# Graph attention on one core: sums over quadrants made by VectorE in place of TensorE's fold products

## The chip, the cores and the metric

The kernel runs on one core of a Trainium2 chip. The metric is the device time of one execution in microseconds (us). Five engines work side by side and meet only at semaphores: TensorE (PE: matrix products; PEld: its weight loads), VectorE (DVE), ScalarE (ACT), GpSimd (POOL) and SyncE (SP), which issues most DMAs. SBUF and PSUM have 128 partitions; 32 neighbouring partitions are called a quadrant here.

## The reference

One layer of attention over 16 graphs of 1024 nodes with 512 features. Rows of x are normalised and cut at zero, three weights make query, key and value, the exponential of the scores is weighted by a sparse adjacency, and each row is divided by its sum.

```python
def _L0_gnn_ref(x, adj, Wq_w, Wq_b, Wk_w, Wk_b, Wv_w, Wv_b):
    query = jnp.einsum('bnd,od->bno', x, Wq_w) + Wq_b
    keyt = jnp.einsum('bnd,od->bno', x, Wk_w) + Wk_b
    value = jnp.einsum('bnd,od->bno', x, Wv_w) + Wv_b
    weight = jnp.einsum('bqd,bkd->bqk', query, keyt)
    weight = adj * jnp.exp(weight)
    weight = weight / jnp.sum(weight, axis=2, keepdims=True)
    return jnp.einsum('bqk,bkd->bqd', weight, value)

h = jnp.maximum(_layernorm(x, axis=-1), 0.0)      # eps 1e-5
x = x + _L0_gnn_ref(h, adj, ...)                  # x (16, 1024, 512), adj (16, 1024, 1024), all fp32
```

## The kernel before

Query and key weights are multiplied once into one matrix mT, so a graph needs u = h mT, the values v = h wv, the scores u h, and the weighted sums. Every operand of a product is held as a high and a low part, and `product` (L717 to L719) issues three matmuls of 128x512 for one exact one: high by high, high by low, low by high.

A graph is one pass of a loop on every engine (15 in a loop, the last written out). TensorE's order within it: eight value tiles V (banks 3, 0, 1, 2 of `work` in turn), eight blocks of uT in the same banks, and 16 units. A unit u (half u // 8 of the queries, key tile u % 8) is a block of twelve scores products into bank u % 2 and, three units later (LAG), a block of twelve products that add the unit into the weighted sums, four output tiles in the four banks of `o_ps`. A half takes eight units; the second half's first weighted sum overwrites o_ps, and waits for each output tile of the first to be out (out_ready).

Between scores and weighted sum a unit goes through ScalarE (exp into e_sb, L412), VectorE (times the transposed adjacency, prob, L641), ScalarE (high part pT_hi, L415) and VectorE (low part pT_lo, L648). VectorE also transposes the adjacency tile of the unit after next (L586), splits u and v into parts (L626, L619), makes the key bias terms (L525), and, for the next graph, the row statistics (L475), transposes of normalised x (L555) and low parts hT_lo (L563). GpSimd adds the probabilities of a half up into prob_sum (L325) and adds the value bias to the loaded residual res (L331). After the last unit of a half VectorE adds up each quadrant's rows (`quadrant_sums`, L593, L596), and `results` takes reciprocals of the row sums (L606) and adds the four scaled output tiles to res (L613).

A row of x lies in pieces on the same place of the four quadrants, so several sums need the four quadrants added up: the key bias s, the mean and variance of a row, and the row sums. Before, each is one TensorE product in fp32 with `fold`, a matrix of ones where two partitions have the same place in their quadrants: `fold_means` and `fold_variances` (L723) after the scores of units 3 and 5, into bank 2 of work; the key bias fold (L807) after uT block 2, into bank 0 of o_ps; `row_sums` (L756) after the scores of unit 10 and before the last weighted sum, into bank 2. VectorE then reads the sums, the same in every quadrant, out of PSUM. As bank 2 holds row sums until `results` has read them, value tile 3 waits for the first v_lo.

Of the kernel before, what the change touches and what calls it, by code (L numbers as in the profile page):

```python
# [26 lines left out]
def adjacency_attention_kernel(nc, x, adj, wq, bq, wk, bk, wv, bv, out):  # L27
    ALU = mybir.AluOpType
    ACT = mybir.ActivationFunctionType
    AX = mybir.AxisListType  # L30
# [3 lines left out]
    EPS = 1e-5  # L34
    B, N, D = x.shape
    BANK = 512
    TILES = N // P
# [5 lines left out]
    SQ = 32  # L43
    QUADS = P // SQ
    RING = 4
    LAG = 3
    assert D == BANK and HALVES == 2 and TPH == CH == QUADS == 4 and B % 2 == 0

# [5 lines left out]

    U_BANK = [(3, 0, 1, 2)[g % 4] for g in range(GROUPS)]
    V_BANK = U_BANK
    SUM_BANK = 2
    MEAN_AT, VAR_AT = 64, 128

    WV_BANK = (0, 1, 2, 0)  # L60
# [10 lines left out]
    with ExitStack() as ctx:  # L71
        def sb(name, shape, dt=F32):
            return ctx.enter_context(nc.sbuf_tensor(name, shape, dt))

        def sem(name):
            return ctx.enter_context(nc.semaphore(name))
# [43 lines left out]
        s_col = sb("s_col", [P, TILES])  # L120
        quad_sum = sb("quad_sum", [P, TILES * QUADS // 2])
        row_inv = sb("row_inv", [P, TILES])

        wk_in = adj_in[:, 0].rearrange("p (c e) q -> p c (e q)", c=CH)
        wq_in = adj_in[:, 1].rearrange("p (c e) q -> p c (e q)", c=CH)
# [31 lines left out]
        wvT_done = sem("wvT_done")  # L157
        mean_done = sem("mean_done")
        var_done = sem("var_done")
        s_done = sem("s_done")  # L160
        uT_done = sem("uT_done")
        v_done = sem("v_done")
        scores_done = sem("scores_done")
        row_sums_done = sem("row_sums_done")
        o_done = sem("o_done")

        bk_rows_ready = sem("bk_rows_ready")
# [26 lines left out]
        sumT_done = sem("sumT_done")  # L194
        quad_sum_ready = sem("quad_sum_ready")
        row_inv_ready = sem("row_inv_ready")
        out_ready = sem("out_ready")

        def summed(b, u):
# [4 lines left out]
        def norm_no(b, half=None):  # L204

            return b + HALVES if half is None else half + 1
# [265 lines left out]
        def _(dve):  # L472
            def row_stats(blocks):
                for n in blocks:
                    dve.bn_stats(stats[:, n], xn[:, n]).then_inc(stats_done, 1)  # L475

            def mean_sums(b, half=None):
                blocks = norm_blocks(half)
                dve.wait_ge(stats_done, BLOCKS * b + blocks.stop)
                dve.reduce_sum(block_sum[:, blocks], means[:, blocks], axis=AX.X).then_inc(mean_sum_ready, 1)  # L480

            def deviations(b, bank, half=None):

                step = [4 * (norm_no(b, half) - 1)]

                def then_wait(ins):
                    step[0] = step[0] + 1
                    ins.then_inc(var_step_done, 1)
                    dve.wait_ge(var_step_done, step[0])

                parts = 2 * QUADS
                blocks = norm_blocks(half)
                count = blocks.stop - blocks.start

                dve.wait_ge(mean_done, norm_no(b, half))
                then_wait(dve.tensor_scalar(minus_mean[:, blocks], bank[:, MEAN_AT + blocks.start:MEAN_AT + blocks.stop],
                                            -1.0 / parts, None, ALU.mult))
                then_wait(dve.tensor_tensor(dev[:, blocks], means[:, blocks],
                                            minus_mean[:, blocks].unsqueeze(2).broadcast_to([P, count, 2]), ALU.add))
                then_wait(dve.scalar_tensor_tensor(out=dev_sq[:, blocks], in0=dev[:, blocks], scalar=float(D // parts),  # L500
                                                   in1=dev[:, blocks], op0=ALU.mult, op1=ALU.mult))
                then_wait(dve.tensor_tensor(dev_sq[:, blocks], dev_sq[:, blocks], squares[:, blocks], ALU.add))
                dve.reduce_sum(block_sum[:, blocks], dev_sq[:, blocks], axis=AX.X).then_inc(var_sum_ready, 1)

            def variance(b, bank, half=None):
                blocks = norm_blocks(half)
                dve.wait_ge(var_done, norm_no(b, half))
                dve.tensor_scalar(var_eps[:, blocks], bank[:, VAR_AT + blocks.start:VAR_AT + blocks.stop],
                                  1.0 / D, EPS, ALU.mult, ALU.add).then_inc(var_ready, 1)

            def normalise(blocks):

# [15 lines left out]

            def key_bias(b):

                dve.wait_ge(s_done, b + 1)
                sums = o_ps[:, 0, 0:BLOCKS].rearrange("p (i a) -> p i a", a=QUADS)
                for a in range(QUADS):
                    rows = slice(a * SQ, (a + 1) * SQ)
                    last = dve.tensor_scalar(s_col[rows, :], sums[rows, :, a], bqk[rows, 0:1], None, ALU.add)
                last.then_inc(s_ready, 1)

            def transpose_xn(b, g):
# [57 lines left out]
                dve.reduce_sum(quad_sum[:, :], spare[:, :].rearrange("p (n c) -> p n c", c=SQ), axis=AX.X  # L596
                               ).then_inc(quad_sum_ready, 1)

            def results(b, half):
                dve.wait_ge(row_sums_done, HALVES * b + half + 1)  # L600
                sums = work[:, SUM_BANK, half * TPH * QUADS:(half + 1) * TPH * QUADS].rearrange(
                    "p (m a) -> p m a", a=QUADS)
                for a in range(QUADS):

                    rows = slice(a * SQ, (a + 1) * SQ)
                    last = dve.reciprocal(row_inv[rows, half * TPH:(half + 1) * TPH], sums[rows, :, a])  # L606
                last.then_inc(row_inv_ready, 1)
                dve.wait_ge(row_inv_ready, HALVES * b + half + 1)
                for m in range(TPH):
                    n = half * TPH + m  # L610
                    dve.wait_ge(res_bv_ready, TILES * b + n + 1)
                    dve.wait_ge(o_done, TILES * b + n + 1)
                    dve.scalar_tensor_tensor(out=res[:, m], in0=o_ps[:, m], scalar=row_inv[:, n:n + 1],  # L613
                                             in1=res[:, m], op0=ALU.mult, op1=ALU.add).then_inc(out_ready, 1)

            def graph(b, following):
# [21 lines left out]
                for u in range(UNITS):  # L638
# [11 lines left out]
                    if following:  # L650

                        if u == 0:
                            mean_sums(b + 1)
                        if u == 3:
                            deviations(b + 1, work[:, SUM_BANK])
                        if u == 5:
                            variance(b + 1, work[:, SUM_BANK])
                        if u >= UNITS - CH:
                            hidden_lo(b + 1, u - (UNITS - CH))
                    if u == TILES:  # L660
                        quadrant_sums(b, 0)
                    if u == TILES + LAG - 1:
                        results(b, 0)
                if following:

                    dve.wait_ge(hT_lo_ready, GROUPS * (b + 1) + CH)
                quadrant_sums(b, 1)
                if following:
                    hidden_half(b + 1, 1)
                results(b, 1)  # L670

            def wvT_low(e):
                dve.wait_ge(wvT_hi_ready, e + 1)
# [40 lines left out]
        def _(pe):  # L714
# [34 lines left out]
                                   hT_hi[:, c, queries], hT_lo[:, c, queries], c == 0, c == CH - 1)  # L749
                last.then_inc(scores_done, 1)  # L750

            def row_sums(b, half):

                pe.wait_ge(quad_sum_ready, HALVES * b + half + 1)
                at = half * TPH * QUADS
                pe.matmul(work[:, SUM_BANK, at:at + TPH * QUADS], fold[:, :], quad_sum[:, :],  # L756
                          start=True, stop=True).then_inc(row_sums_done, 1)

            def weighted_sum(b, u):

                half, i = divmod(u, TILES)
# [11 lines left out]
            def graph(b, following):  # L773

                for i in range(TILES):
                    if i % TPH == 0:

                        pe.wait_ge(hT_lo_ready, GROUPS * b + CH * (i // TPH + 1))
                    if i == 3:

                        pe.wait_ge(v_lo_ready, TILES * b + 1)
                    elif i >= 4:
                        pe.wait_ge(v_lo_ready, TILES * b + i - 3)
                    rows = slice(i * P, (i + 1) * P)
                    for c in range(CH):
                        last = product(work[:, V_BANK[i]], hT_hi[:, c, rows], hT_lo[:, c, rows],
                                       wvT_hi[:, c], wvT_lo[:, c], c == 0, c == CH - 1)
                    last.then_inc(v_done, 1)
# [3 lines left out]
                for g in range(GROUPS):  # L792
# [8 lines left out]
                        last = product(work[:, U_BANK[g]], mT_hi[:, c, outs], mT_lo[:, c, outs],  # L801
                                       hT_hi[:, c, cols], hT_lo[:, c, cols], c == 0, c == CH - 1)
                    last.then_inc(uT_done, 1)
                    if g == 2:

                        pe.wait_ge(s_block_ready, BLOCKS * b + BLOCKS)
                        pe.matmul(o_ps[:, 0, 0:BLOCKS], fold[:, :], s_block[:, :], start=True, stop=True  # L807
                                  ).then_inc(s_done, 1)
                for u in range(UNITS):
                    scores(b, u)  # L810
                    if following and u == 3:
                        fold_means(b + 1, work[:, SUM_BANK])
                    if following and u == 5:
                        fold_variances(b + 1, work[:, SUM_BANK])
                    if u == TILES + 2:
                        row_sums(b, 0)
                    if u >= LAG:
                        weighted_sum(b, u - LAG)
                weighted_sum(b, UNITS - 3)
                weighted_sum(b, UNITS - 2)  # L820
                row_sums(b, 1)
                weighted_sum(b, UNITS - 1)

            def by_feature(w, c):
# [88 lines left out]
```

## Time and profile before

| | |
|---|---|
| median of 3 runs | 2163.28 us (2163.16 to 2163.29) |
| the profiled execution, its own time | 2162.43 us |
| its span, first to last instruction | 2160.6 us |
| granted TensorE clock, mean | 0.999 |
| busy: PE, PEld, DVE, ACT, POOL | 99%, 82%, 72%, 36%, 29% |
| one graph, start to start | 131.87 us |

Busy is the share of the span in which an engine had an instruction in work. The chain of work that ended last is followed back from the last instruction, at each step to what released it. In a timeline a row is one instruction, or several alike (x4) from the first one's start to the last one's end; in square brackets stands how long the engine was idle before and who ended that. Matmuls overlap: one is recorded with 0.39 us, while the next starts 0.23 us after it. An fp32 matmul stands as two records.

### The profile page before, as it was taken

How to read it: one execution, taken by the hardware profiler on the slowest of the kernel's cores; microseconds unless marked ns; L12 is line 12 of the kernel's file. 1: busy time of each engine (PE TensorE's matmuls, PEld its weight loads, DVE VectorE, ACT ScalarE, POOL GpSimd, SP SyncE). 2: the span in 40 equal slices, each digit the busy share in tenths (PEclk: the TensorE clock that was granted, in tenths of full speed). 3: DMA queues.
4: the chain of work that ended last, by engine and by line, in shares of the span. 5: the costliest groups of instructions: out<-in, count | busy, mean ns of one | idle time of the engine just before them, and what ended most of it. 6: DMA issues, size and time to landing. Idle time of an engine off the chain costs nothing.

```text
span 2160.6 us, 29185 instructions
## 1 busy us (share of the span) xinstructions
PE 2149.6 (99%) x9452; PEld 1765.3 (82%) x9452; DVE 1552.8 (72%) x3353; ACT 774.9 (36%) x1399; POOL 623.5 (29%) x410
## 2 busy tenths in 40 slices
PE   8999999999999999999999999999999999999999
PEld 4888888888888888888888888888888888888887
DVE  6767787676877768677686776768767687776855
ACT  3233342433424234252333424334242342523321
POOL 3141421404224042330424214142240422404222
PEclk9999999999999999999999999999999999999999
DMA  5424133332333332323332333313233223233211
GB/s 132 88 79 98 39 112 63 97 78 58 98 74 81 78 78 78 78 78 90 85 84 52 95 80 84 91 42 114 58 97 78 58 98 78 78 78 78 78 40 59
DMA packets 215369, 172.02 MB, mean 80 GB/s; under 512 B 8432, under 2 KB 205040, under 8 KB 207216
## 3 DMA queue, kind: packets, MB, share of 16 engines
q1 hardware_dynamic: 210384, 168.33, 31.0%
q10 hardware_dynamic: 4896, 2.89, 0.6%
q14 instruction: 79, 0.65, 0.1%
q8 instruction: 10, 0.16, 0.0%
HBM read 137.63 MB, written 33.55 MB: 79 GB/s over the span
## 4 chain that ended last, share of the span: by engine, by line
PE 99%; DVE 0%; ACT 0%; DMA 0%; issue 0%; SPq 0%; DVEq 0%
PE work L717 21%; PE work L719 21%; PE work L718 21%; PE o_ps L717 11%; PE o_ps L719 11%; PE o_ps L718 11%; PE o_ps L832 1%; DMA adj_in<-in_L_gnn_Wq_w_dram 0%; PE work L723 0%; PE work L756 0%; PE work L870 0%; DVE res L613 0%; PE o_ps L807 0%; DVE prob L555 0%; PE work L839 0%; ACT mT_hi L461 0%
## 5 line engine op out<-in xcount | busy, mean ns | idle before, releaser
L641 DVE TENSOR_TENSOR prob<-e_sb,prob 128x512 f32<-128x512 f32 x256 | 219.6, 858 | 366.9 <-ACT e_sb L412 363.2
L717 PE MATMUL o_ps<-v_hi,pT_hi 128*128 128x512 f32 x1024 | 404.5, 395 | 0.0
L718 PE MATMUL o_ps<-v_lo,pT_hi 128*128 128x512 f32 x1024 | 398.9, 390 | 0.0
L719 PE MATMUL o_ps<-v_hi,pT_lo 128*128 128x512 f32 x1024 | 398.9, 390 | 0.0
L717 PE MATMUL work<-hT_hi,uT_hi 128*128 128x512 f32 x1024 | 398.3, 389 | 0.0
L718 PE MATMUL work<-hT_lo,uT_hi 128*128 128x512 f32 x1024 | 398.3, 389 | 0.0
L719 PE MATMUL work<-hT_hi,uT_lo 128*128 128x512 f32 x1024 | 398.3, 389 | 0.0
L325 POOL TENSOR_TENSOR prob_sum<-prob 128x512 f32<-128x512 f32 x32 | 41.4, 1293 | 1041.5 <-DVE prob L641 1041.5
L412 ACT ACTIVATE e_sb<-work,s_col 128x512 f32<-128x512 f32 x256 | 175.5, 686 | 456.0 <-PE work L719 456.0
L325 POOL TENSOR_TENSOR prob_sum<-prob_sum,prob 128x512 f32<-128x512 f32 x192 | 262.8, 1369 | 242.6 <-DVE prob L641 242.6
L586 DVE STREAM_TRANSPOSE prob<-adj_in 128x512 f32<-128x512 f32 x256 | 280.6, 1096 | 0.0
L331 POOL TENSOR_TENSOR res<-res,bv_rep 128x512 f32<-128x512 f32 x128 | 215.4, 1683 | 208.4 <-DMA res<-in_x_dram 208.4
L415 ACT ACTIVATE pT_hi<-prob 128x512 fp32r<-128x512 f32 x256 | 162.1, 633 | 241.0 <-DVE prob L641 241.0
L719 PEld LDWEIGHTS o_ps<-v_hi,pT_lo 128*128 128x128 f32 x1024 | 192.2, 188 | 40.9
L717 PEld LDWEIGHTS work<-hT_hi,uT_hi 128*128 128x128 f32 x1024 | 192.2, 188 | 39.9
L719 PEld LDWEIGHTS work<-hT_hi,uT_lo 128*128 128x128 f32 x1024 | 192.2, 188 | 39.9
L718 PEld LDWEIGHTS work<-hT_lo,uT_hi 128*128 128x128 f32 x1024 | 192.2, 188 | 39.9
L648 DVE TENSOR_TENSOR pT_lo<-prob,pT_hi 128x512 fp32r<-128x512 f32 x256 | 223.3, 872 | 1.4 <-ACT pT_hi L415 1.4
L717 PEld LDWEIGHTS o_ps<-v_hi,pT_hi 128*128 128x128 f32 x1024 | 192.4, 188 | 38.2
L718 PEld LDWEIGHTS o_ps<-v_lo,pT_hi 128*128 128x128 f32 x1024 | 192.5, 188 | 38.0
L717 PE MATMUL work<-hT_hi,mT_hi 128*128 128x512 f32 x512 | 200.9, 392 | 0.0
L717 PE MATMUL work<-wvT_hi,hT_hi 128*128 128x512 f32 x512 | 200.0, 391 | 0.8 <-DVE v_lo L619 0.8
(85 smaller groups left out, 3008.5 us busy)
## 6 DMA issues: line engine op xcount, KB each, us to landing
adj_in<-in_adj_dram SPq DMA_DIRECT2D x256, 256.0 KB, 4.6
res<-in_x_dram SPq DMA_DIRECT2D x32, 1024.0 KB, 4.8
out_dram<-res SPq DMA_DIRECT2D x31, 1024.0 KB, 3.9
xn<-in_x_dram SPq DMA_DIRECT2D x122, 256.0 KB, 5.5
xn<-in_x_dram ACTq DMA_DIRECT2D x6, 256.0 KB, 11.8
adj_in<-in_L_gnn_Wk_w_dram SPq DMA_DIRECT2D x4, 256.0 KB, 7.7
adj_in<-in_L_gnn_Wq_w_dram SPq DMA_DIRECT2D x4, 256.0 KB, 8.1
res<-in_L_gnn_Wv_w_dram ACTq DMA_DIRECT2D x1, 1024.0 KB, 10.9
```

The lines of the kernel that those rows point to most:

```text
L325: pool.tensor_tensor(prob_sum[:, :], before, prob[:, u % RING], ALU.add).then_inc(sum_ready, 1)
L331: pool.tensor_tensor(res[:, m], res[:, m], bv_rep[:, :], ALU.add).then_inc(res_bv_ready, 1)
L412: act.activation(e_sb[:, u % 2], work[:, u % 2], ACT.Exp, bias=s_col[:, i:i + 1]).then_inc(exp_ready, 1)
L415: act.activation(pT_hi[:, u % RING], prob[:, u % RING], ACT.Copy).then_inc(pT_hi_ready, 1)
L586: dve.transpose(prob[:, u % RING].rearrange("p (n c) -> p n c", c=SQ), adj_in[:, keys].rearrange("p n (r m) -> p n r m", m=TPH)[:, :, :, m ...
L641: dve.tensor_tensor(prob[:, u % RING], e_sb[:, u % 2], prob[:, u % RING], ALU.mult).then_inc(prob_ready, 1)
L648: dve.tensor_tensor(pT_lo[:, u % RING], prob[:, u % RING], pT_hi[:, u % RING].bitcast(F32), ALU.subtract).then_inc(pT_lo_ready, 1)
L717: pe.matmul(out_ps, lhs_hi, rhs_hi, start=first, stop=False)
L718: pe.matmul(out_ps, lhs_hi, rhs_lo, start=False, stop=False)
L719: return pe.matmul(out_ps, lhs_lo, rhs_hi, start=False, stop=last)
L832: last = pe.matmul(o_ps[:, e], by_feature(wk_in, c)[:, e], by_feature(wq_in, c), start=(c == 0), stop=(c == CH - 1))
```

## The change

The 78 fold products inside the 16 graphs go, and with them TensorE's wait at value tile 3. The four in the setup stay. In their place VectorE gathers the four quadrants side by side in the first 32 partitions (`gathered`), reduces them to one (`total`), and spreads the result back to the quadrants in the instruction that used it before. Key bias and row sums are gathered by four copies; for the means and the variances the reductions that made the partial sums now run once for each quadrant and write into gathered. VectorE waits for itself on two new semaphores.

```diff
+            def reduce_gathered(no, count):
+                dve.wait_ge(quads_gathered, QUADS * no + QUADS)
+                dve.reduce_sum(total[:, 0:count], gathered[:, :, 0:count].rearrange("p g n -> p n g"), axis=AX.X
+                               ).then_inc(total_ready, 1)
+                dve.wait_ge(total_ready, no + 1)
+            def quadrant_total(no, parts, count):
+                for g in range(QUADS):
+                    dve.tensor_copy(gathered[:, g, 0:count], parts[g * SQ:(g + 1) * SQ, 0:count]
+                                    ).then_inc(quads_gathered, 1)
+                reduce_gathered(no, count)
+            def gathered_mean_sums(b):
+                dve.wait_ge(stats_done, BLOCKS * b + BLOCKS)
+                for g in range(QUADS):
+                    dve.reduce_sum(gathered[:, g], means[g * SQ:(g + 1) * SQ], axis=AX.X).then_inc(quads_gathered, 1)
...
+                    reduce_gathered(TOTALS * (b - 1) + 1, BLOCKS)
+                    for g in range(QUADS):
+                        last = dve.tensor_scalar(minus_mean[g * SQ:(g + 1) * SQ, :], total[:, :],
+                                                 -1.0 / parts, None, ALU.mult)
...
             def key_bias(b):
-                dve.wait_ge(s_done, b + 1)
-                sums = o_ps[:, 0, 0:BLOCKS].rearrange("p (i a) -> p i a", a=QUADS)
+                dve.wait_ge(s_block_ready, BLOCKS * b + BLOCKS)
+                quadrant_total(TOTALS * b, s_block, BLOCKS)
+                sums = total[:, :].rearrange("p (i a) -> p i a", a=QUADS)
                 for a in range(QUADS):
                     rows = slice(a * SQ, (a + 1) * SQ)
-                    last = dve.tensor_scalar(s_col[rows, :], sums[rows, :, a], bqk[rows, 0:1], None, ALU.add)
+                    last = dve.tensor_scalar(s_col[rows, :], sums[:, :, a], bqk[0:SQ, 0:1], None, ALU.add)
...
-            def results(b, half):
-                dve.wait_ge(row_sums_done, HALVES * b + half + 1)
-                sums = work[:, SUM_BANK, half * TPH * QUADS:(half + 1) * TPH * QUADS].rearrange(
-                    "p (m a) -> p m a", a=QUADS)
+            def results(b, half, no):
+                dve.wait_ge(quad_sum_ready, HALVES * b + half + 1)
+                quadrant_total(no, quad_sum, TPH * QUADS)
+                sums = total[:, 0:TPH * QUADS].rearrange("p (m a) -> p m a", a=QUADS)
                 for a in range(QUADS):
                     rows = slice(a * SQ, (a + 1) * SQ)
-                    last = dve.reciprocal(row_inv[rows, half * TPH:(half + 1) * TPH], sums[rows, :, a])
+                    last = dve.reciprocal(row_inv[rows, half * TPH:(half + 1) * TPH], sums[:, :, a])
...
-                    if i == 3:
-                        pe.wait_ge(v_lo_ready, TILES * b + 1)
-                    elif i >= 4:
+                    if i >= 4:
                         pe.wait_ge(v_lo_ready, TILES * b + i - 3)
...
-                    if following and u == 3:
-                        fold_means(b + 1, work[:, SUM_BANK])
-                    if following and u == 5:
-                        fold_variances(b + 1, work[:, SUM_BANK])
-                    if u == TILES + 2:
-                        row_sums(b, 0)
```

The variance's scaling is spread over the quadrants like the mean's; the key bias fold after uT block 2 and the second `row_sums` go in the same way.

VectorE at unit 10 of a graph, before: the low part of the unit's probabilities, then `results` of the first half.

```order
L641 TENSOR_TENSOR prob<-e_sb,prob 128x512 [waits adjT_ready,exp_ready]
L584 ISA [waits adj_half1_loaded]
L586 STREAM_TRANSPOSE prob<-adj_in 128x512 [waits pT_lo_ready,sum_ready]
L648 TENSOR_TENSOR pT_lo<-prob,pT_hi 128x512 [waits pT_hi_ready]
L606 RECIPROCAL row_inv<-work 32x4 [waits row_sums_done]
L606 RECIPROCAL row_inv<-work 32x4 x3
L613 SCALAR_TENSOR_TENSOR res<-o_ps,row_inv,res 128x512 [waits o_done,res_bv_ready,row_inv_ready]
```

The same place after (L692 is the low part, L489 the copies, L482 the reduction, L657 the output tiles).

```order
L685 TENSOR_TENSOR prob<-e_sb,prob 128x512 [waits adjT_ready,exp_ready]
L628 ISA [waits adj_half1_loaded]
L630 STREAM_TRANSPOSE prob<-adj_in 128x512 [waits pT_lo_ready,sum_ready]
L692 TENSOR_TENSOR pT_lo<-prob,pT_hi 128x512 [waits pT_hi_ready]
L489 COPY gathered<-quad_sum 32x16 [waits quad_sum_ready]
L489 COPY gathered<-quad_sum 32x16 x3
L482 TENSOR_REDUCE total<-gathered 32x16 [waits quads_gathered]
L650 RECIPROCAL row_inv<-total 32x4 [waits total_ready]
L650 RECIPROCAL row_inv<-total 32x4 x3
L657 SCALAR_TENSOR_TENSOR res<-o_ps,row_inv,res 128x512 [waits o_done,res_bv_ready,row_inv_ready]
```

Five instructions, and two waits of VectorE on itself, have come between the low part and the reciprocals, which no longer wait for TensorE.

TensorE at the same unit, before: the end of scores block 10, the row-sum fold and the start of weighted sum 7.

```order
L718 MATMUL work<-hT_lo,uT_hi 128x512
L719 MATMUL work<-hT_hi,uT_lo 128x512
L754 ISA
L756 MATMUL work<-quad_sum,fold 128x16 [waits quad_sum_ready]
L717 MATMUL o_ps<-v_hi,pT_hi 128x512 [waits pT_lo_ready]
```

After, where L761 to L763 are the three matmuls of a product.

```order
L761 MATMUL work<-hT_hi,uT_hi 128x512
L762 MATMUL work<-hT_lo,uT_hi 128x512
L763 MATMUL work<-hT_hi,uT_lo 128x512
L761 MATMUL o_ps<-v_hi,pT_hi 128x512 [waits pT_lo_ready]
L762 MATMUL o_ps<-v_lo,pT_hi 128x512
```

The weighted sum follows the scores with nothing between.

## Rows read from the trace of the kernel before

**Rows 1.** The chain of work that ended last, shares of the span by engine

```profile
PE 99%; DVE 0%; ACT 0%; DMA 0%; issue 0%; SPq 0%; DVEq 0%
```

**Rows 2.** Groups by line and shape: count | busy us, mean ns | idle before

```profile
L756 PE MATMUL work<-quad_sum,fold 128*128 128x16 f32 x64 | 9.2, 220 | 0.0
L723 PE MATMUL work<-block_sum,fold 128*128 128x32 f32 x60 | 9.0, 232 | 0.0
L807 PE MATMUL o_ps<-s_block,fold 128*128 128x32 f32 x32 | 4.8, 232 | 0.0
```

**Rows 3.** Timeline of TensorE at the first scores: start us, duration us, instruction

```profile
90.74 0.39 PE L717 MATMUL work<-hT_hi,uT_hi 128*128 128x512 f32 x1
...
92.78 0.39 PE L717 MATMUL work<-hT_hi,uT_hi 128*128 128x512 f32 x1
```

**Rows 4.** Timeline of TensorE around a row-sum fold

```profile
140.02 0.39 PE L719 MATMUL work<-hT_hi,uT_lo 128*128 128x512 f32 x1
140.25 0.29 PE L756 MATMUL work<-quad_sum,fold 128*128 128x16 f32 x2
...
142.99 0.39 PE L719 MATMUL o_ps<-v_hi,pT_lo 128*128 128x512 f32 x1
```

**Rows 5.** Timeline of TensorE before and after a key-bias fold at 76.87 us

```profile
76.64 0.39 PE L719 MATMUL work<-hT_hi,mT_lo 128*128 128x512 f32 x1
...
79.18 0.39 PE L717 MATMUL work<-hT_hi,mT_hi 128*128 128x512 f32 x1
```

**Rows 6.** Timeline of VectorE at the results of the first half

```profile
142.81 0.98 DVE L648 TENSOR_TENSOR pT_lo<-prob,pT_hi 128x512 fp32r<-128x512 f32 x1
143.71 0.75 DVE L606 RECIPROCAL row_inv<-work 32x4 f32<-32x4 f32 x4
144.50 2.73 DVE L613 SCALAR_TENSOR_TENSOR res<-o_ps,row_inv,res 128x512 f32<-128x512 f32 x4
```

**Rows 7.** Groups by line and shape, VectorE: count | busy us, mean ns | idle before

```profile
L613 DVE SCALAR_TENSOR_TENSOR res<-o_ps,row_inv,res 128x512 f32<-128x512 f32 x128 | 87.3, 745 | 1.2
...
L525 DVE DVE_READ_ACCUMULATOR spare<-xn,c_block 128x1 f32 x512 | 42.1, 82 | 0.0
...
L606 DVE RECIPROCAL row_inv<-work 32x4 f32<-32x4 f32 x128 | 22.7, 177 | 4.8 <-PE work L756 3.5
...
L498 DVE TENSOR_TENSOR dev<-stats,minus_mean 128x64 f32<-128x64 f32 x15 | 16.5, 1098 | 0.5
L535 DVE TENSOR_SCALAR s_col<-o_ps,bqk 32x8 f32<-32x8 f32 x64 | 14.1, 220 | 0.7
...
L503 DVE TENSOR_REDUCE block_sum<-dev_sq 128x32 f32<-128x64 f32 x15 | 3.3, 220 | 0.5
```

**Rows 8.** Timeline of TensorE at the second half's first weighted sum

```profile
145.94 0.39 PE L717 MATMUL o_ps<-v_hi,pT_hi 128*128 128x512 f32 x1
```

**Rows 9.** Timeline of VectorE in the first graph, v_lo of value tile 0

```profile
54.22 0.68 DVE L619 TENSOR_TENSOR v_lo<-work,v_hi 128x512 fp32r<-128x512 f32 x1
```

**Rows 10.** Timeline of TensorE in the first graph, at a wait for that v_lo

```profile
54.96 0.50 PE L717 MATMUL work<-wvT_hi,hT_hi 128*128 128x512 f32 x1 [0.84 <-DVE v_lo L619]
...
57.60 0.39 PE L719 MATMUL work<-wvT_hi,hT_lo 128*128 128x512 f32 x1
```

**Rows 11.** Timeline of GpSimd around the first half's results

```profile
141.94 1.30 POOL L325 TENSOR_TENSOR prob_sum<-prob_sum,prob 128x512 f32<-128x512 f32 x1 [4.14 <-DVE prob L641]
156.31 1.29 POOL L331 TENSOR_TENSOR res<-res,bv_rep 128x512 f32<-128x512 f32 x1 [13.07 <-DMA res<-in_x_dram]
```

**Rows 12.** Timeline of VectorE: uT_lo 5, v_lo 0 of the next graph, last results

```profile
86.81 0.75 DVE L626 SCALAR_TENSOR_TENSOR uT_lo<-work,a_col,uT_hi 128x512 fp32r<-128x512 f32 x1
...
185.85 0.69 DVE L619 TENSOR_TENSOR v_lo<-work,v_hi 128x512 fp32r<-128x512 f32 x1 [1.53 <-ACT v_hi L398]
...
2153.79 0.75 DVE L606 RECIPROCAL row_inv<-work 32x4 f32<-32x4 f32 x4 [3.49 <-PE work L756]
```

**Rows 13.** Timeline of TensorE, start of value tile 4 in the second graph

```profile
189.70 0.39 PE L717 MATMUL work<-wvT_hi,hT_hi 128*128 128x512 f32 x1
```

More of the change, by code:

```diff
@@ L45, in adjacency_attention_kernel @@
     RING = 4
+    TOTALS = 5
     LAG = 3
@@ L56, in adjacency_attention_kernel @@
     V_BANK = U_BANK
-    SUM_BANK = 2
     MEAN_AT, VAR_AT = 64, 128
@@ L122, in adjacency_attention_kernel @@
         row_inv = sb("row_inv", [P, TILES])
+        gathered = sb("gathered", [SQ, QUADS, BLOCKS])
+        total = sb("total", [SQ, BLOCKS])
         wk_in = adj_in[:, 0].rearrange("p (c e) q -> p c (e q)", c=CH)
@@ L159, in adjacency_attention_kernel @@
         var_done = sem("var_done")
-        s_done = sem("s_done")
         uT_done = sem("uT_done")
@@ L163, in adjacency_attention_kernel @@
         scores_done = sem("scores_done")
-        row_sums_done = sem("row_sums_done")
         o_done = sem("o_done")
@@ L196, in adjacency_attention_kernel @@
         row_inv_ready = sem("row_inv_ready")
+        quads_gathered = sem("quads_gathered")
+        total_ready = sem("total_ready")
         out_ready = sem("out_ready")
@@ L493, in deviations @@
                 count = blocks.stop - blocks.start
-                dve.wait_ge(mean_done, norm_no(b, half))
-                then_wait(dve.tensor_scalar(minus_mean[:, blocks], bank[:, MEAN_AT + blocks.start:MEAN_AT + blocks.stop],
-                                            -1.0 / parts, None, ALU.mult))
+                if bank is None:
+                    reduce_gathered(TOTALS * (b - 1) + 1, BLOCKS)
+                    for g in range(QUADS):
+                        last = dve.tensor_scalar(minus_mean[g * SQ:(g + 1) * SQ, :], total[:, :],
+                                                 -1.0 / parts, None, ALU.mult)
+                else:
+                    dve.wait_ge(mean_done, norm_no(b, half))
+                    last = dve.tensor_scalar(minus_mean[:, blocks],
+                                             bank[:, MEAN_AT + blocks.start:MEAN_AT + blocks.stop],
+                                             -1.0 / parts, None, ALU.mult)
+                then_wait(last)
                 then_wait(dve.tensor_tensor(dev[:, blocks], means[:, blocks],
@@ L502, in deviations @@
                 then_wait(dve.tensor_tensor(dev_sq[:, blocks], dev_sq[:, blocks], squares[:, blocks], ALU.add))
-                dve.reduce_sum(block_sum[:, blocks], dev_sq[:, blocks], axis=AX.X).then_inc(var_sum_ready, 1)
+                if bank is None:
+                    dve.wait_ge(total_ready, TOTALS * (b - 1) + 2)
+                    for g in range(QUADS):
+                        dve.reduce_sum(gathered[:, g], dev_sq[g * SQ:(g + 1) * SQ], axis=AX.X
+                                       ).then_inc(quads_gathered, 1)
+                else:
+                    dve.reduce_sum(block_sum[:, blocks], dev_sq[:, blocks], axis=AX.X).then_inc(var_sum_ready, 1)
             def variance(b, bank, half=None):
                 blocks = norm_blocks(half)
-                dve.wait_ge(var_done, norm_no(b, half))
-                dve.tensor_scalar(var_eps[:, blocks], bank[:, VAR_AT + blocks.start:VAR_AT + blocks.stop],
-                                  1.0 / D, EPS, ALU.mult, ALU.add).then_inc(var_ready, 1)
+                if bank is None:
+                    reduce_gathered(TOTALS * (b - 1) + 2, BLOCKS)
+                    for g in range(QUADS):
+                        last = dve.tensor_scalar(var_eps[g * SQ:(g + 1) * SQ, :], total[:, :],
+                                                 1.0 / D, EPS, ALU.mult, ALU.add)
+                else:
+                    dve.wait_ge(var_done, norm_no(b, half))
+                    last = dve.tensor_scalar(var_eps[:, blocks], bank[:, VAR_AT + blocks.start:VAR_AT + blocks.stop],
+                                             1.0 / D, EPS, ALU.mult, ALU.add)
+                last.then_inc(var_ready, 1)
             def normalise(blocks):
@@ L652, in graph @@
                         if u == 0:
-                            mean_sums(b + 1)
+                            gathered_mean_sums(b + 1)
                         if u == 3:
-                            deviations(b + 1, work[:, SUM_BANK])
+                            deviations(b + 1, None)
                         if u == 5:
-                            variance(b + 1, work[:, SUM_BANK])
+                            variance(b + 1, None)
                         if u >= UNITS - CH:
@@ L662, in graph @@
                     if u == TILES + LAG - 1:
-                        results(b, 0)
+                        results(b, 0, TOTALS * b + (3 if following else 1))
                 if following:
@@ L669, in graph @@
                     hidden_half(b + 1, 1)
-                results(b, 1)
+                results(b, 1, TOTALS * b + (4 if following else 2))
             def wvT_low(e):
@@ L750, in scores @@
                 last.then_inc(scores_done, 1)
[L752 to L757, printed above, removed]
             def weighted_sum(b, u):
@@ L803, in graph @@
                     last.then_inc(uT_done, 1)
[L804 to L808, printed above, removed]
                 for u in range(UNITS):
                     scores(b, u)
-                    if following and u == 3:
-                        fold_means(b + 1, work[:, SUM_BANK])
-                    if following and u == 5:
-                        fold_variances(b + 1, work[:, SUM_BANK])
-                    if u == TILES + 2:
-                        row_sums(b, 0)
                     if u >= LAG:
@@ L820, in graph @@
                 weighted_sum(b, UNITS - 2)
-                row_sums(b, 1)
                 weighted_sum(b, UNITS - 1)
```

## The prediction, made before the changed kernel was run

> **What bounds the kernel now.** I read the chain of work that ended last first. TensorE holds 99% of it and no other engine reaches 1% [rows 1], so a microsecond counts only if it is taken out of, or put into, TensorE's stream. Next I took that stream's pace from the timeline: nine products start between 90.74 and 92.78 us, so one product of 128x512 takes 0.2267 us [rows 3]. The loop over 16 graphs issues its products at this pace with two exceptions: the small fold products, and one wait in the first graph, taken up below. Everything else is a question of slack: how long before TensorE needs it VectorE has finished each thing that TensorE waits for. I took these distances from the timelines, the end of the releasing VectorE instruction against the start of the product that waits for it.
>
> **What is removed.** An fp32 fold stands in the trace as two pairs of weight load and matmul, so the groups by line hold 64, 60 and 32 records for 32 row-sum folds, 30 statistics folds inside the loop and 16 key-bias folds [rows 2]. Their recorded 0.22 or 0.23 us is not their price, as matmuls overlap; the price is how far they push the products. From 140.02 to 142.99 us there are twelve product starts with a row-sum fold among them: 2.97 - 12 x 0.2267 = 0.25 us [rows 4]. From 76.64 to 79.18 us there are ten with a key-bias fold: 2.54 - 2.267 = 0.27 us [rows 5]; the statistics folds have the same 32 columns. The sum: 32 x 0.25 + 46 x 0.27 = 8.0 + 12.4 = 20.4 us, all on the path. Nothing hides it, so if that were all, the profiled execution of 2162.43 us would come to 2142.0. The setup's four statistics folds stay.
>
> **What is added, and where it meets the path.** VectorE gets four copies and a reduction for each row sum and for the key bias, and per-quadrant reductions, a total and per-quadrant scalings for the two statistics. About 30 small instructions a graph at 0.2 us are 6 us in a graph of 132 us; VectorE is 72% busy, so in general this is hidden. Four places decide whether it is.
>
> First, the results of the first half of a graph. After the low part of probability tile 10 (L648) VectorE takes four reciprocals and then adds the four output tiles out of the o_ps banks; TensorE may not start the weighted sums of the second half, which overwrite these banks, before each tile is out (out_ready). VectorE's order there is L648 at 142.81, reciprocals at 143.71 to 144.46, first output tile at 144.50 [rows 6], which at 0.745 us [rows 7] ends at 145.25. TensorE starts the product that waits for it at 145.94 [rows 8]. The slack is 0.69 us, and every graph repeats it. It is the smallest slack that the changed kernel keeps, and the change eats it from both ends:
> - TensorE comes earlier. The whole VectorE chain there starts from the end of scores block 10, and the row-sum fold stands behind that block. Without it TensorE arrives at 140.02 + 25 x 0.2267 = 145.69, and the slack is 0.44.
> - VectorE comes later. The reciprocals now follow four copies of 32x16, a wait on its own semaphore, a reduction from 64 to 16 elements a partition, and another such wait. The four reciprocals, also one quadrant after another, took 0.75 us for 4 elements each [rows 6]; L503 with 64 elements takes 0.220 against their 0.177 [rows 7], under 1 ns an element, so 12 more put the copies at 0.78. A reduction of 64 elements takes L503's 0.22. A wait on its own semaphore leaves 0.035 us, as between the reciprocals' end at 144.46 and 144.50 [rows 6]. Together 0.78 + 0.22 + 0.07 = 1.07 us later.
>
> So the first output tile ends at 146.32, 0.63 us after TensorE wants it. What a late release costs is shown once, in the first graph: v_lo ended at 54.22 + 0.68 = 54.90 [rows 9], the waiting product started at 54.96, and the one eleven products later at 57.60 [rows 10]; 57.60 - 11 x 0.2267 - 54.90 = 0.20 us are lost on top of the wait, since the weight load is held too. The loss is therefore 146.32 + 0.20 - 145.69 = 0.83 us a graph, or in general the added VectorE time less 0.24. The other three output tiles follow 0.68 us apart [rows 6], as do the products that need them, so they add nothing. Sixteen graphs lose 13.3 us.
>
> This price has no row of its own kind, since no copy from quadrant to quadrant is in the trace. From below: the shortest VectorE record is the accumulator read, 0.082 us [rows 7]; four of these make the addition 0.33 + 0.22 + 0.07 = 0.62 and the loss 0.38, 6.1 us in all. From above: the four s_col instructions at 0.220 [rows 7] with their gaps are 0.92, with 8 more elements each 0.96; with 0.24 for the reduction the addition is 1.27 and the loss 1.03, 16.5 us. I take the reciprocals' price, as they are the nearest in form, size and quadrant order.
>
> A small instruction of 4 elements takes 0.177 us here [rows 7]. The Trainium skill, "VectorE: DVE Perf Modes", section "The TRN2 errata — SBUF-src ops pay a fixed extra latency per instruction", has a table by which an SBUF copy costs 58 cycles plus its elements over the speed-up, and says under it that the fixed part measured is nearer 150. My estimate from the table is 0.07 us a copy, an addition of 0.57 and 2148 us; from the 150 it is 0.165 us, which the rows agree with.
>
> Second, the scores of a graph. They wait for uT_lo number 5, which ended at 86.81 + 0.75 = 87.56 [rows 12]; scores started at 90.74 [rows 3]. The key bias ahead of it grows by about 1.1 us and leaves 2.1. Third, the next graph's value tile 4, which waits for the first v_lo, behind the second half's results: it ended at 185.85 + 0.69 = 186.54 [rows 12], the tile started at 189.70 [rows 13]. 3.16 - 1.07 - 0.25 leaves 1.8. The old wait at tile 3, 2.72 us earlier and so with only some 0.4 to spare, goes with the change. Fourth, the last results of the kernel: VectorE sat idle 3.49 us there for the fold [rows 12], which covers the addition, and the end stays tied to the last products. The longer chain of means and variances lies in units 0 to 5: from unit 2 on, five blocks of twelve products, 13.6 us, stand between a unit's scores and its weighted sum, and the VectorE work of a unit takes some 3. I cost all of these at nothing.
>
> **The sum.** 20.4 - 13.3 = 7.1 us gained: 2162.43 - 7.1 = 2155.3 for an execution like the profiled one, and as that lies 0.85 under the median of the runs shown, 2163.28 - 7.1 = **2156.2 us**.
>
> **Rivals**, all on the median's scale.
> - *Cheap copies.* At the accumulator read's price the loss is 6.1 us and the time 2149.0. Against it: the accumulator read only stores a sum that is there; the shortest instruction that computes in rows 7 takes 0.177. Only under an addition of 0.24 would no wait be left, at 2142.9.
> - *Dear small instructions.* At the s_col price the time is 2163.28 - 20.4 + 16.5 = 2159.4, and a little more for crossing from one quadrant to another ends within 0.2%. For it: the later of four quadrant instructions are the longer ones. Against it: s_col reads a scalar operand as well, which a copy does not.
> - *VectorE held behind GpSimd at the first-half results: slower.* The dev instruction L498 shows what this looks like, 1.098 us for 64 elements [rows 7] while GpSimd adds. If the copies met a GpSimd add of 1.3 us [rows 11], the addition would be 2.4, the loss 2.1 a graph or 34 us, and the time 2177. The kernel is slower by 0.2% once the loss is (20.4 + 4.3) / 16 = 1.54, that is from a hold of 0.71 on. Against it: GpSimd's add starts at 141.94, ends at 143.24, 0.47 us before the copies, and the next is at 156.31 [rows 11], since it waits for a load that waits for these results. Both engines start from the same tile, so the change does not move them against each other.
>
> Such holds are a rule of the Trainium skill, "SBUF — State Buffer", section "Who interferes with whom": an fp32 copy from SBUF to SBUF can take the port pair shared with GpSimd, and the later of the two waits out the other's whole instruction. By that rule the trace agrees that copies at 143.71 meet no one; at the statistics it would make the chain wait, where there is slack.
>
> That the folds were hidden, so that nothing is gained, is ruled out by the pace in rows 4 and 5.
>
> **How the numbers follow.** Forecast 2156.2: 0.64. Cheap copies: 0.16; no wait left: 0.03; dear instructions: 0.12; held behind GpSimd: 0.05. A measurement of this kernel tells about 0.2% (4.3 us) from no change. The forecast with its neighbours on the fast side holds 0.83, within 0.2% is 0.12, slower 0.05. The range runs from 2148.5, just under the lower bound, to 2160.5, above the upper one; outside are the held case, the case with no wait and the tail of the dear one.
>
> **What would show it.** In the changed profile no fold stands in the loop, and the product pace stays 0.2267. In the list of waits TensorE waits for the output tiles (res) 16 times, each showing about 0.5 us of idle, 8 us in all; the copies take 0.17 to 0.20 us, the reduction 0.22, and reciprocals start 1.07 us after the first copy. No other wait of TensorE on VectorE grows. I am wrong if TensorE waits elsewhere as well (v_lo at value tile 4 first), if the copies are under 0.1 or over 0.25 us, or if that wait is missing.

## The result, and the profile of the changed kernel

| | before | after |
|---|---|---|
| median of 6 runs | 2163.28 us | 2155.07 us |
| lowest and highest | 2163.05, 2163.84 | 2154.51, 2155.80 |
| the profiled execution, its span | 2162.43, 2160.6 | 2154.89, 2152.8 |
| one graph, start to start | 131.87 | 131.40 |

The changed kernel is faster by 8.2 us: the ratio of the runs is 0.9963, 95% interval 0.9953 to 0.9973. The forecast was 2156.2 us, with a range of 2148.5 to 2160.5.

The page of the changed kernel, busy time and the chain that ended last:

```profile
PE 2133.2 (99%) x9296; PEld 1746.4 (81%) x9296; DVE 1636.0 (76%) x3803; ACT 776.9 (36%) x1399; POOL 624.0 (29%) x410
...
PE 95%; DVE 3%; issue 1%; ACT 1%; DMA 0%; SPq 0%; DVEq 0%; ACTq 0%
```

TensorE has lost 156 records, the two of each of the 78 folds. The chain, which was TensorE alone [rows 1], now runs through VectorE for 3% of the span and through ScalarE: it leaves TensorE wherever TensorE waits. Where that is stands in the list of waits (engine and line, what it waited for: us in total, times, longest):

```profile
PE o_ps L761 <- DVE res L657: 9.3, 16, 0.7
```

Once in each graph TensorE stands before the second half's first weighted sum and waits for an output tile. It is TensorE's only wait inside the graphs. The timeline of VectorE at that place in the first graph, which answers to [rows 6]:

```profile
140.95 0.98 DVE L692 TENSOR_TENSOR pT_lo<-prob,pT_hi 128x512 fp32r<-128x512 f32 x1
141.85 0.74 DVE L489 COPY gathered<-quad_sum 32x16 f32<-32x16 f32 x4
142.62 0.25 DVE L482 TENSOR_REDUCE total<-gathered 32x16 f32<-32x64 f32 x1
142.91 0.72 DVE L650 RECIPROCAL row_inv<-total 32x4 f32<-32x4 f32 x4
143.66 2.73 DVE L657 SCALAR_TENSOR_TENSOR res<-o_ps,row_inv,res 128x512 f32<-128x512 f32 x4
```

and of TensorE, which answers to [rows 8]:

```profile
143.60 0.39 PE L763 MATMUL work<-hT_hi,uT_lo 128*128 128x512 f32 x1
144.56 0.47 PE L761 MATMUL o_ps<-v_hi,pT_hi 128*128 128x512 f32 x1 [0.57 <-DVE res L657]
144.87 0.40 PE L762 MATMUL o_ps<-v_lo,pT_hi 128*128 128x512 f32 x1
...
146.71 0.39 PE L761 MATMUL o_ps<-v_hi,pT_hi 128*128 128x512 f32 x1
```

From the first copy to the first output tile VectorE takes 143.66 - 141.85 = 1.81 us, where reciprocals alone took 0.79 [rows 6]: 1.02 us are added. TensorE's ten products from 143.60 to 146.71 take 3.11 us for 2.27 at full pace, a loss of 0.84 a graph. The copies cost 0.161 us each and 0.74 together, the reduction 0.257, and the reciprocals, which read SBUF here, 0.169 for 0.177 before (groups by line and shape: count | busy us, mean ns | idle before):

```profile
L650 DVE RECIPROCAL row_inv<-total 32x4 f32<-32x4 f32 x128 | 21.6, 169 | 2.4
L489 DVE COPY gathered<-quad_sum 32x16 f32<-32x16 f32 x128 | 20.7, 161 | 3.0
...
L482 DVE TENSOR_REDUCE total<-gathered 32x16 f32<-32x64 f32 x32 | 8.2, 257 | 1.1
```

The first graph shows a third thing. Before, TensorE waited in it for the first v_lo, 0.84 us idle ahead of the product at 54.96 [rows 10]. In the changed kernel the same stretch runs through; value tile 3 begins with the product at 54.07 (timeline of TensorE):

```profile
53.61 0.39 PE L762 MATMUL work<-wvT_lo,hT_hi 128*128 128x512 f32 x1
53.84 0.39 PE L763 MATMUL work<-wvT_hi,hT_lo 128*128 128x512 f32 x1
54.07 0.39 PE L761 MATMUL work<-wvT_hi,hT_hi 128*128 128x512 f32 x1
54.29 0.39 PE L762 MATMUL work<-wvT_lo,hT_hi 128*128 128x512 f32 x1
```

### The profile page after: what moved, and what is told of

Same layout as the page of the kernel before. It is cut to its first block, busy times and chain, and to the rows that moved or that the text cites. A ratio compares the mean times of both kernels' runs of the same rounds, so it can differ in the third digit from the quotient of the medians.

```text
span 2152.8 us, 29383 instructions
## 1 busy us (share of the span) xinstructions
PE 2133.2 (99%) x9296; PEld 1746.4 (81%) x9296; DVE 1636.0 (76%) x3803; ACT 776.9 (36%) x1399; POOL 624.0 (29%) x410
## 4 chain that ended last, share of the span: by engine, by line
PE 95%; DVE 3%; issue 1%; ACT 1%; DMA 0%; SPq 0%; DVEq 0%; ACTq 0%
PE work L761 21%; PE work L762 21%; PE work L763 21%; PE o_ps L761 10%; PE o_ps L762 10%; PE o_ps L763 10%; PE o_ps L854 1%; DVE pT_lo L692 1%; DVE res L657 1%; DVE prob L630 1%; ACT e_sb L414 1%; DVE row_inv L650 0%; DVE gathered L489 0%; DMA adj_in<-in_L_gnn_Wq_w_dram 0%; DVE total L482 0%
## 5 line engine op out<-in xcount | busy, mean ns | idle before, releaser
L685 DVE TENSOR_TENSOR prob<-e_sb,prob 128x512 f32<-128x512 f32 x256 | 212.0, 828 | 282.3 <-ACT e_sb L414 281.4
L761 PE MATMUL o_ps<-v_hi,pT_hi 128*128 128x512 f32 x1024 | 399.7, 390 | 9.3 <-DVE res L657 9.3
L763 PE MATMUL o_ps<-v_hi,pT_lo 128*128 128x512 f32 x1024 | 398.5, 389 | 0.0
L761 PE MATMUL work<-hT_hi,uT_hi 128*128 128x512 f32 x1024 | 398.3, 389 | 0.0
L763 PE MATMUL work<-hT_hi,uT_lo 128*128 128x512 f32 x1024 | 398.3, 389 | 0.0
L327 POOL TENSOR_TENSOR prob_sum<-prob_sum,prob 128x512 f32<-128x512 f32 x192 | 270.5, 1409 | 224.5 <-DVE prob L685 224.5
L333 POOL TENSOR_TENSOR res<-res,bv_rep 128x512 f32<-128x512 f32 x128 | 208.3, 1627 | 225.2 <-DMA res<-in_x_dram 225.2
L761 PEld LDWEIGHTS o_ps<-v_hi,pT_hi 128*128 128x128 f32 x1024 | 192.1, 188 | 55.5 <-issue 15.6
L763 PEld LDWEIGHTS work<-hT_hi,uT_lo 128*128 128x128 f32 x1024 | 192.2, 188 | 40.0
L761 PEld LDWEIGHTS work<-hT_hi,uT_hi 128*128 128x128 f32 x1024 | 192.2, 188 | 40.0
L763 PEld LDWEIGHTS o_ps<-v_hi,pT_lo 128*128 128x128 f32 x1024 | 192.2, 188 | 40.1
L692 DVE TENSOR_TENSOR pT_lo<-prob,pT_hi 128x512 fp32r<-128x512 f32 x256 | 223.4, 873 | 1.4 <-ACT pT_hi L417 1.4
L761 PE MATMUL work<-wvT_hi,hT_hi 128*128 128x512 f32 x512 | 199.9, 390 | 0.0
L763 PE MATMUL work<-wvT_hi,hT_lo 128*128 128x512 f32 x512 | 199.7, 390 | 0.0
```

The costliest lines, as they stand in the source:

```text
L327: pool.tensor_tensor(prob_sum[:, :], before, prob[:, u % RING], ALU.add).then_inc(sum_ready, 1)
L333: pool.tensor_tensor(res[:, m], res[:, m], bv_rep[:, :], ALU.add).then_inc(res_bv_ready, 1)
L685: dve.tensor_tensor(prob[:, u % RING], e_sb[:, u % 2], prob[:, u % RING], ALU.mult).then_inc(prob_ready, 1)
L692: dve.tensor_tensor(pT_lo[:, u % RING], prob[:, u % RING], pT_hi[:, u % RING].bitcast(F32), ALU.subtract).then_inc(pT_lo_ready, 1)
L761: pe.matmul(out_ps, lhs_hi, rhs_hi, start=first, stop=False)
L763: return pe.matmul(out_ps, lhs_lo, rhs_hi, start=False, stop=last)
```

## The experiments

All were made on the chip beside runs of the kernel before, at 2163.0 us in the first group of four and 2162.8 in the second of two. The last column is worked out from the first products of the second and the last graph in each timeline, divided by 14.

| run | median us | ratio, 95% interval | a graph, us |
|---|---|---|---|
| before | 2163.28 | | 131.87 |
| after | 2155.07 | 0.9963 (0.9953 to 0.9973) | 131.40 |
| e1_totals_early | 2142.00 | 0.9902 (0.9886 to 0.9919) | 130.56 |
| e2_inverses_early | 2141.49 | 0.9901 (0.9884 to 0.9917) | 130.56 |
| e3_stats_and_key_only | 2150.91 | 0.9945 (0.9929 to 0.9962) | 131.05 |
| e4_row_sums_only | 2167.55 | 1.0022 (1.0013 to 1.0032) | 132.23 |
| e5_wait_at_tile3 | 2164.73 | 1.0010 (1.0000 to 1.0019) | 131.94 |
| e6_two_more_copies | 2162.16 | 0.9997 (0.9987 to 1.0007) | 131.87 |

**The same work at another place.** Theory: what the change gives back hangs on one late release. Rival: it hangs on VectorE's added work, wherever that lies.

```diff
                     if u == TILES:
                         quadrant_sums(b, 0)
+                        row_totals(b, 0, TOTALS * b + (3 if following else 1))
                     if u == TILES + LAG - 1:
-                        results(b, 0, TOTALS * b + (3 if following else 1))
+                        results(b, 0)
```

> The changed kernel with one thing moved: for the first half of a graph VectorE makes the total (four copies, reduction) right behind its quadrant sums in unit 8, where it is idle, and only the reciprocals stay in unit 10. Instructions and folds are those of the changed kernel. Theory (the loss is one late release, at out_ready, 0.85 us in each of 16 graphs): the first output tile comes 1.03 us earlier, slack about 0.44 us, no wait of TensorE on it is left; 13.6 us are gained over the changed kernel, 2141.5 us. Rival (VectorE's added work costs as such, or the folds gave less than 20.4 us): the same work at another place gives the same time, 2155 us.

Measured: 2142.0 us, 13.1 under the changed kernel. The timeline of VectorE in the first graph of this run:

```profile
133.16 0.69 DVE L640 TENSOR_REDUCE quad_sum<-spare 128x16 f32<-128x512 f32 x1
133.88 0.75 DVE L489 COPY gathered<-quad_sum 32x16 f32<-32x16 f32 x4
134.66 0.25 DVE L482 TENSOR_REDUCE total<-gathered 32x16 f32<-32x64 f32 x1
135.67 0.69 DVE L687 TENSOR_TENSOR prob<-e_sb,prob 128x512 f32<-128x512 f32 x1 [0.75 <-ACT e_sb L414]
...
143.64 0.71 DVE L652 RECIPROCAL row_inv<-total 32x4 f32<-32x4 f32 x4
...
144.39 0.75 DVE L659 SCALAR_TENSOR_TENSOR res<-o_ps,row_inv,res 128x512 f32<-128x512 f32 x1
```

The copies and the reduction cost what they did, but now lie in time in which VectorE waited for ScalarE anyway; 0.75 us of that wait are still left behind them. The first output tile ends at 144.39 + 0.75 = 145.14, and TensorE's timeline has the product that needs it at its full pace:

```profile
145.40 0.39 PE L767 MATMUL work<-hT_hi,uT_lo 128*128 128x512 f32 x1
145.62 0.39 PE L765 MATMUL o_ps<-v_hi,pT_hi 128*128 128x512 f32 x1
```

The slack is 0.48 us, and a graph takes 130.56 us, which is 576 products of 0.22667: TensorE loses nothing in a graph any more. So it was the place, and the rival falls.

Next the reciprocals move along:

```diff
-            def results(b, half, no):
+            def row_inverses(b, half, no):
...
                 last.then_inc(row_inv_ready, 1)
+            def results(b, half):
                 dve.wait_ge(row_inv_ready, HALVES * b + half + 1)
...
                         quadrant_sums(b, 0)
+                        row_inverses(b, 0, TOTALS * b + (3 if following else 1))
```

> As e1_totals_early, but the four reciprocals of the first half move to unit 8 too. Theory: the slack at the second half's first weighted sum grows by another 0.75 us, to about 1.2, and is worth nothing, as no wait was left; 2141.5 us, the same as e1_totals_early. Rival: if part of the wait was left there, this is faster still by what was left.

Measured: 2141.49 us, the same graph of 130.56 us. Another 0.75 us of slack bought nothing, as expected of a wait that is gone. This version beats both kernels, by 1.0% the one before.

**Each half of the change alone.** In the first the row sums stay with TensorE; in the second everything else does.

```diff
-    TOTALS = 5
+    TOTALS = 3
...
+                    if u == TILES + 2:
+                        row_sums(b, 0)
...
                 weighted_sum(b, UNITS - 2)
+                row_sums(b, 1)
```

> Half of the change: key bias and statistics by VectorE, the row sums by TensorE's fold as before, with its bank and the wait at value tile 3. Theory: 46 folds of 0.27 us go and no release that matters comes later, so 2163.28 - 12.5 = 2150.8 us, faster than the whole change; the wait at value tile 3 in the first graph (1.1 us) stays. Rival (a fold costs less than its push, or the longer VectorE chains of the statistics cost something): 2155 to 2163 us.

Measured: 2150.91 us. A graph is 0.82 us shorter than before, three folds of 0.273, and faster than the whole change. The seven added instructions for each statistic and the five for the key bias cost nothing.

```diff
                 dve.wait_ge(row_sums_done, HALVES * b + half + 1)
-                sums = work[:, SUM_BANK, half * TPH * QUADS:(half + 1) * TPH * QUADS].rearrange(
+                quadrant_total(no, quad_sum, TPH * QUADS)
+                sums = total[:, 0:TPH * QUADS].rearrange("p (m a) -> p m a", a=QUADS)
...
-                    if u == TILES + 2:
-                        row_sums(b, 0)
```

> The other half: row sums by VectorE, key bias and statistics by the folds as before; without the wait at value tile 3. Theory: 32 folds of 0.25 us are gained, 7.9 us, and 1.1 us in the first graph, while the late release costs 16 x 0.85 = 13.6 us: slower than before, 2163.28 - 9.0 + 13.6 = 2167.9 us. Rival (the loss hangs on VectorE's total work): about a third of the added VectorE time is here, so a third of the loss, 4.5 us, 2158.8 us.

Measured: 2167.55 us, slower than before by 0.22% (0.13 to 0.32). The list of waits has the wait of the changed kernel, 16 times again:

```profile
PE o_ps L735 <- DVE res L631: 9.4, 16, 0.7
```

The two halves add up: a graph gains 0.82 us by one and loses 0.36 by the other, 0.46 together, and by the whole change it gains 0.47. The medians agree, all taken against 2163.28: 12.4 us gained by one and 4.3 lost by the other, 8.1 together beside 8.2 for the whole change.

**The wait that went along.** The changed kernel with TensorE's wait at value tile 3 put back:

```diff
-                    if i >= 4:
+                    if i == 3:
+                        pe.wait_ge(v_lo_ready, TILES * b + 1)
+                    elif i >= 4:
```

> The changed kernel with TensorE's wait for the first v_lo put back at value tile 3, which it no longer needs. Theory (this wait is the term that the prediction left out): in the first graph 1.1 us come back; in the other 15 graphs tile 3 starts 2.72 us before tile 4, whose distance to that v_lo is 2.0 to 2.5 us in the changed kernel, so TensorE comes 0.2 to 0.7 us too early and loses 0.2 more for each release, 0.4 to 0.9 us in each; 8 to 14 us in all: 2155.07 + 11 = 2166 us, 2163 to 2169. Rival (the wait is harmless, and the first graph got faster for another reason): 2155 us.

Measured: 2164.73 us, 9.7 more than the changed kernel. A second wait appears in the list beside the first:

```profile
PE o_ps L761 <- DVE res L657: 9.4, 16, 0.7
...
PE work L761 <- DVE v_lo L663: 4.0, 13, 1.0
```

A graph grows by 0.54 us, and the first one takes 134.0 us where the changed kernel takes 132.9. Dropping this wait is therefore more than tidying: with it nothing of the gain is left (ratio to the kernel before 1.0010, 1.0000 to 1.0019).

**The slope.** Two more copies ahead of the total of the first half:

```diff
+                if half == 0:
+                    for g in (1, 2):
+                        dve.tensor_copy(extra[:, g - 1, 0:TPH * QUADS], quad_sum[g * SQ:(g + 1) * SQ, :])
                 quadrant_total(no, quad_sum, TPH * QUADS)
```

> The changed kernel with two more copies of 32x16, into a tile of their own, ahead of the total of the first half's row sums. Theory: the late release is on the path, so each copy's start to start of 0.194 us counts in full in each graph: 2 x 0.194 x 16 = 6.2 us, 2161.3 us. Rival (the release has slack left, or something else there ends later): less than 2 us more.

Measured: 2162.16 us, 7.1 more than the changed kernel, and 0.47 a graph where 0.39 was expected. The wait on the output tile grew with them:

```profile
PE o_ps L765 <- DVE res L661: 16.9, 16, 1.2
```

Two small instructions use up almost all of the gain of the whole change. Where the 0.47 a graph comes from is in VectorE's timeline:

```profile
142.54 0.97 DVE L696 TENSOR_TENSOR pT_lo<-prob,pT_hi 128x512 fp32r<-128x512 f32 x1
143.54 0.34 DVE L648 COPY extra<-quad_sum 32x16 f32<-32x16 f32 x2
143.89 0.75 DVE L490 COPY gathered<-quad_sum 32x16 f32<-32x16 f32 x4
```

The two copies take 0.35 us up to the next one's start (143.54 to 143.89), a little under the 0.39 expected. The other 0.11 is a later start: the first copy starts 0.03 us after the low part's end, while in the changed kernel it starts 0.08 before it (141.85 against 140.95 + 0.98). Together VectorE is 0.46 us later and a graph takes 0.47 more, so the place has a slope of one. This first copy differs from that of the changed kernel in that it reads the second quadrant, and in the tile that it writes; which of these delays it, no run separates.

## Why the prediction held, and the term it left out

- *TensorE's stream sets the time, and a fold costs its push.* Right. e3 takes away 46 folds and gains 12.1 to 12.4 us for the 12.4 of the sum.
- *One place decides: the first half's results.* Right; e1 moves the work away from it and all of the loss comes back, e4 has the loss without the rest, e6 makes it larger.
- *Its size.* The forecast was 1.07 us added and 0.83 lost a graph; measured were 1.02 and 0.84. Two errors met, and that they cancel is luck. VectorE was later by less than forecast: the copies came out at 0.74 for 0.78, the reduction at 0.25 for 0.22, and the reciprocals at 0.72 where the sum kept their 0.75. And the product started 0.15 us after the first output tile's end (144.56, against 143.66 + 0.75), where the row of the first graph had 0.06 (54.96, against 54.90 [rows 9, 10]), so that a release cost 0.84 - (144.41 - 143.83) = 0.26 instead of the 0.20 taken, 143.83 being where the product would have started at full pace. The trace of the changed kernel shows where that time goes. The code has two waits ahead of this product, for the low part and for the output tile, and the trace has an instruction of its own for the second (timelines leave such instructions out): it runs from 144.46 to 144.51, and the weight load follows at 144.53. All 16 graphs have it with the same 0.051 us; at the wait for v_lo in the kernel before the weight load itself waits, and starts 0.05 us after v_lo's end. No run takes this one thing alone.
- *Cheap or dear copies.* Neither: 0.161 us, just under the 0.17 to 0.20 that the forecast named as its sign. The Trainium skill, "VectorE: DVE Perf Modes", section "The TRN2 errata — SBUF-src ops pay a fixed extra latency per instruction", has a fixed part of 58 cycles in its table and of about 150 as measured below it. The estimates from these were 0.07 and 0.165 us a copy, and the copies of this trace go with the 150.
- *Nothing else waits.* Right in the changed kernel: no other wait on VectorE stands in the list. Scores start 2.10 us after their uT_lo for the 2.1 forecast; value tile 4 comes 1.8 to 3.0 us after its v_lo, for 1.8.
- *The step that failed* is the sentence that the old wait at tile 3 "goes with the change", costed at nothing. The stall of the first graph, which the same text used as the price list for a late release, was this very wait. Its removal gives back 1.1 us: the first graph takes 132.9 us after and 134.5 before, 1.6 less where the others are 0.47 less, and e5, with the wait back, makes the first graph 1.1 longer again. With it and the measured loss of 16 x 0.84 = 13.4 the sum is 20.4 + 1.1 - 13.4 = 8.1, beside the 8.2 measured; the forecast's was 20.4 - 13.3 = 7.1. The interval of the ratio, some 5.8 to 10.2 us, holds both: it is the timelines and e5 that show the missing term, not the total.
- *The pace.* The forecast counted two exceptions to it; there is a third, the same before and after, so that it leaves the difference alone. The first products of the first graph start 0.43 us apart in both kernels, which costs 1.5 us. In the changed kernel the granted clock was 0.50 from 44.0 to 47.2 us, the level of 1.2 GHz, behind sixteen products of one column and two of 512 in the setup, and 1.00 from 48.0 on.

## What to carry to other kernels

Where one engine's stream sets the time, list for each of its waits how long before it the releaser has finished; a change that gives this engine less and another one more is decided at the smallest of these distances, and each microsecond added beyond that distance counts in every round of the loop, however idle the other engine is on average. If an instruction that is added can be made as soon as its input exists, put it there and not where its result is used: here that was worth 13 us, more than the change itself. And look at what every wait that disappears was doing in the trace, the first round of a loop included.

## What else the runs showed of the hardware

An fp32 instruction from SBUF to SBUF stood behind GpSimd, as the forecast expected at the statistics. At the statistics of unit 3 the changed kernel has this in the timelines of VectorE and GpSimd:

```profile
105.48 1.41 DVE L520 TENSOR_SCALAR minus_mean<-total 32x32 f32<-32x32 f32 x4
106.92 0.24 DVE L528 TENSOR_TENSOR dev<-stats,minus_mean 128x64 f32<-128x64 f32 x1
```

```profile
104.56 1.74 POOL L333 TENSOR_TENSOR res<-res,bv_rep 128x512 f32<-128x512 f32 x1
```

The four scalings take 1.41 us together; three of them take 0.17 each and the first 0.85, until 0.03 us after GpSimd's end at 106.30. Before, the same scaling read PSUM, and the instruction behind it (L498), with two inputs from SBUF, was the one held [rows 7]; now that one takes 0.24. The hold has moved from one instruction to the other, 0.68 us where it was 0.86. The Trainium skill, "SBUF — State Buffer", section "Who interferes with whom", names both kinds: a tensor_scalar can run in a mode that takes the port pair shared with GpSimd and has to wait out the GpSimd instruction that came first, and a tensor_tensor with two inputs from SBUF contends with GpSimd's reads. The trace agrees: the held scaling ended 0.03 us after GpSimd, the held L498 0.08 us (107.30 against 107.22 in the first graph). At the first half's results GpSimd was idle (its add ended at 141.38, the copies began at 141.85), and no copy was held.

The copy of e6 that reads another quadrant than the instruction ahead of it, and starts only after that one's end, fits the Trainium skill, "VectorE: DVE Perf Modes", section "Two Vector instructions with no wait between them", by which an instruction starts only when every earlier one has finished if its input starts in another quadrant than the last one read there. The trace agrees with its 0.03 us after the end for 0.08 before it, but no run here took the quadrant alone.
